# Splits moved from GpSimd to VectorE, new keys' probabilities gathered, one batch's keys loaded a stage earlier, and the end of the output stage cut finer

### Which function is being tuned?

```python
x = x + attn(conv(x, ..., length), w_qkv, w_dense)   # 32 query heads, 8 key heads, D = 128, causal
x = x + ffn(paged(x, Wq, Wk, Wv, Wo, ..., block_table, cache_len), lora_A, lora_B, W, bias, lora_weights)

# paged: 8 key heads, 4 query heads each; 16 pages of 32 cached keys and 32 new keys per batch
kc = k_cache[block_table].reshape(bsz, L, HK, D)
k_all, v_all = concatenate([kc, k]), concatenate([vc, v])        # 512 + 32 = 544 keys
valid = (arange(L) < cache_len) for cached keys, True for new keys
probs = softmax(where(valid, q @ k_all.T * SCALE, -1e30))
o = einsum('bhqk,bkhd->bqhd', probs, v_all)
y = einsum('bse,de->bsd', o, Wo)

# ffn: one product with W plus the LoRA terms
out = y @ (W + sum_n SCALE * lora_w[n] * lora_B[n] @ lora_A[n]).T + bias
```

### What was edited?

- In `gqa` VectorE makes the weights' remainders, in four pieces of each, at places between its other work; GpSimd has no work left there. The first half's exponentials and its normalisation come earlier in their engines' order, and the first head has an order of its own. The loads of the next stage's first weights are issued inside the last head.
- In `cached_attention` the new keys lie behind the cached ones in every step. ScalarE copies four heads' new probabilities into one tile, and TensorE turns them with one matmul where it had two. The new keys are loaded once per batch where they had been loaded twice.
- Queries and new keys of batch 0, and the cache lengths, are loaded in `cached_qkv`.
- In `output_ffn` the first half of the first head's input is split in four pieces, and TensorE waits for each. The last product is done in three passes, with its operands split by ScalarE and VectorE during the last head.

```diff
 C_CAUSAL = C_SPOS + 1
 C_KEYPOS = C_CAUSAL + S
-C_PART = C_KEYPOS + S + KEYS
...
+                    sp.wait_ge(w_lo_ready, EC * HK)
+                    sp.dma_start(weights.raw[:, 0, :, 0:E], w_next[:, :, 0:E]).then_inc(w_next_in, 16)
+                    sp.wait_ge(wd_lo_ready, G * HK)
+                    sp.dma_start(weights.raw[:, 1, :, 0:E], w_next[:, :, E:2 * E]).then_inc(w_next_in, 16)
+                else:
...
-            for slot, used in ((0, w_lo_ready), (1, wd_lo_ready)):
-                sp.wait_ge(used, HK)
-                sp.dma_start(weights.raw[:, slot, :, 0:E], w_next[:, :, slot * E:(slot + 1) * E]).then_inc(w_next_in, 16)
...
+            def split_next():
+                act.wait_ge(w_next_in, 16)
+                act.wait_ge(proj_done, VT + HK * QT)
+                nc.scalar.activation(w_hi[:, :, 0:E], w_raw[:, :, 0:E], ACT.Copy).then_inc(w_hi_ready, 1)
...
-                exponentials(k, 0)
-                if not last:
+                    if i == QT - 2:
+                        exponentials(k, 0)
+                if last:
+                    split_next()
+                else:
                     split_w(k + 1)
...
-                nc.scalar.activation(wd_hi[:, :, :], wd_raw[:, :, :], ACT.Copy).then_inc(wd_hi_ready, 1)
+                for c in range(G):
+                    nc.scalar.activation(wd_hi[:, c, :], wd_raw[:, c, :], ACT.Copy).then_inc(wd_hi_ready, 1)
...
-        @block.gpsimd
-        def _(pool):
-            def split_lo(k):
-                pool.wait_ge(w_hi_ready, k + 1)
-                nc.gpsimd.tensor_tensor(w_lo[:, :, :], w_raw[:, :, :], w_hi[:, :, :].bitcast(F32), ALU.subtract).then_inc(w_lo_ready, 1)
-
-            split_lo(0)
-
-            def body(k, first, last):
-                if not last:
-                    split_lo(k + 1)
-                pool.wait_ge(wd_hi_ready, k + 1)
-                nc.gpsimd.tensor_tensor(wd_lo[:, :, :], wd_raw[:, :, :], wd_hi[:, :, :].bitcast(F32), ALU.subtract).then_inc(wd_lo_ready, 1)
-
-            heads(body, pool)
-            pool.wait_ge(w_hi_ready, HK + 1)
-            nc.gpsimd.tensor_tensor(w_lo[:, :, 0:E], w_raw[:, :, 0:E], w_hi[:, :, 0:E].bitcast(F32), ALU.subtract).then_inc(w_lo_ready, 1)
...
+            def split_w(k, c):
+
+                cols = slice(0, 5 * D if not isinstance(k, int) or k < HK else E)
+                if c == 0:
+                    v.wait_ge(w_hi_ready, k + 1)
+                v.tensor_tensor(w_lo[:, c, cols], w_raw[:, c, cols], w_hi[:, c, cols].bitcast(F32), ALU.subtract).then_inc(w_lo_ready, 1)
+
+            def split_wd(k):
+                for c in range(G):
+                    v.wait_ge(wd_hi_ready, G * k + c + 1)
+                    v.tensor_tensor(wd_lo[:, c, :], wd_raw[:, c, :], wd_hi[:, c, :].bitcast(F32), ALU.subtract).then_inc(wd_lo_ready, 1)
+
             def body(k, first, last):
-                add = (lambda i: None) if first else (lambda i: add_out(k - 1, i))
+                if first:
+                    centre(k, 0)
+                    normalise(k, 0, first)
+                    centre(k, 1)
+                    for c in range(2):
+                        split_w(1, c)
+                    normalise(k, 1, first)
+                    for c in range(2, EC):
+                        split_w(1, c)
+                    for hf in range(2):
+                        split_values(k, hf)
+                    return
+                add = lambda i: add_out(k - 1, i)
+                split_wd(k - 1)
                 centre(k, 0)
+                normalise(k, 0, first)
                 add(0)
-                normalise(k, 0, first)
+                centre(k, 1)
                 add(1)
+                split_w(k + 1, 0)
                 add(2)
-                centre(k, 1)
+                normalise(k, 1, first)
                 add(3)
                 split_values(k, 0)
-                normalise(k, 1, first)
-                for i in range(EC, OT):
-                    add(i)
+                add(4)
+                split_w(k + 1, 1)
+                split_w(k + 1, 2)
+                add(5)
+                split_w(k + 1, 3)
+                add(6)
+                add(7)
+                if last:
+                    split_wd(k)
                 split_values(k, 1)
...
             v.memset(top[:, :, :], 0.0).then_inc(out_added, 2)
+            for c in range(EC):
+                split_w(0, c)
             heads(body, v)
...
-                if i == 0:
-                    pe.wait_ge(wd_lo_ready, k + 1)
...
                 for g in range(G):
+                    if i == 0:
+                        pe.wait_ge(wd_lo_ready, G * k + g + 1)
...
-            sp.dma_start(keys[:, j + 1, :, :].rearrange("p h s -> p (h s)"),
+            sp.dma_start(keys[:, j, :, :].rearrange("p h s -> p (h s)"),
                          k_pages[bass.ds(numbers[j], 1), :, :].rearrange("o d n -> (o d) n")).then_inc(done, 16)
 
+    def load_new(self, sp, b, queries, keys, done, qk):
+
+        mine = qk[bass.ds(b, 1), :, :].rearrange("o d n -> (o d) n")
+        sp.dma_start(queries, mine[:, HK * S:(HK + HQ) * S]).then_inc(done, 16)
+        sp.dma_start(keys[:, NPP, :, :].rearrange("p h s -> p (h s)"), mine[:, 0:HK * S]).then_inc(done, 16)
...
+                    if last and i == TT + 3:
+
+                        sp.wait_ge(x_kept, 16)
+                        sp.wait_ge(stored[0], 16 * ((m - 1) * PAIR // 4 + TT // 4 + 1))
+                        tables.load_new(sp, 0, x_res[:, 0, :], tables.keys_0, tables.kq_in_0, qk)
 
...
+        mask = sb("mask", [P, 2, KEYS])
+        probs = sb("probs4", [P, 8, KEYS])
+        probs_n = sb("probs4_n", [P, 2, NEW, S])
...
-        HAS = (slice(1, NPP + 2), slice(0, NPP + 1))
...
-        probs_of = lambda i: probs[:, i // 2 % 4, i % 2 * KEYS:(i % 2 + 1) * KEYS]
...
-                    mine = qk[bass.ds(b, 1), :, :].rearrange("o d n -> (o d) n")
-                    sp.dma_start(queries[:, slot, :], mine[:, KW:KW + HQ * S]).then_inc(done, 16)
-                    sp.dma_start(keys[slot][:, 0:NPP + 2:NPP + 1, :, :].rearrange("p n h s -> p n (h s)"), bc(mine[:, 0:KW], 1, [P, 2, KW])).then_inc(done, 16)
-                    if first and slot == 0:
-                        sp.dma_start(len_i[:, :], io["cache_len"].partition_broadcast(P)).then_inc(len_in, 16)
-                    else:
+                    if not (first and slot == 0):
+                        tables.load_new(sp, b, queries[:, slot, :], keys[slot], done, qk)
                         tables.load_keys(sp, numbers, range(NPP), keys[slot], done, k_pages)
...
-                nc.scalar.activation(k_hi[:, i % 2, :].rearrange("p (n s) -> p n s", s=S), keys[slot][:, HAS[i % 2], k, :], ACT.Copy).then_inc(k_hi_ready, 1)
+                nc.scalar.activation(k_hi[:, i % 2, :].rearrange("p (n s) -> p n s", s=S), keys[slot][:, :, k, :], ACT.Copy).then_inc(k_hi_ready, 1)
...
+            def gather_new(m, i):
+
+                if i % NEW == NEW - 1:
+                    q = i // NEW
+                    n = m * QUADS + q
+                    act.wait_ge(probs_ready, m * RB + i + 1)
+                    if not (isinstance(n, int) and n < 2):
+                        act.wait_ge(new_turned, n - 1)
+                    nc.scalar.activation(probs_n[:, q % 2, :, :], probs[:, q % 2 * NEW:(q % 2 + 1) * NEW, CACHE:KEYS],
+                                         ACT.Copy).then_inc(new_gathered, 1)
...
+                    step_of(m, i - 3, first, gather_new)
...
-            v.memset(pool_carrier[:, :], 1.0).then_inc(len_ready, 1)
-            v.wait_ge(len_in, 16)
-            v.tensor_copy(len_f[:, :], len_i[:, :]).then_inc(len_ready, 1)
-            v.wait_ge(len_ready, 2)
+            v.memset(pool_carrier[:, :], 1.0).then_inc(carrier_ready, 1)
+            v.wait_ge(tables.len_ready, 1)
...
-                    at = i % 2 * S + n * P
-                    mm = pe.transpose(p_turn[:, n, :], probs_of(i)[:, at:at + P], ident)
+                    mm = pe.transpose(p_turn[:, n, :], probs[:, i % 8, n * P:(n + 1) * P], ident)
                 mm.then_inc(turned, 1)
                 if i % NEW == NEW - 1:
 
-                    for a in range(2):
-                        mm = pe.matmul(p_val[2 * a * S:2 * (a + 1) * S, 0, P:2 * P], probs[:, (i // 2 - 1 + a) % 4, CACHE:CACHE + 2 * S], ident,
-                                       start=False, stop=True, skip_group_check=True)
-                    mm.then_inc(new_turned, 1)
+                    pe.wait_ge(new_gathered, m * QUADS + i // NEW + 1)
+                    pe.matmul(p_val[:, 0, P:2 * P], probs_n[:, i // NEW % 2, :, :].rearrange("p h s -> p (h s)"), ident,
+                              start=False, stop=True, skip_group_check=True).then_inc(new_turned, 1)
...
+
+        y_part = lambda o, i: o[:, halves[i // EC], :].rearrange("p b n -> p (b n)")[:, i % EC * E:(i % EC + 1) * E]
...
-                    sp.wait_ge(o_lo_ready, 2 * k + 2)
```

(112 more changed lines are left out.)

18 lines of the change are left out of this document (5 added, 13 removed).

### What does the profiler show before the change?

The page is one execution under the profiler, slowest core; times in us unless marked ns, Lnnn a source line. Parts: engine busy times, 40 slices in busy tenths (PEclk is TensorE's granted clock), DMA queues, the critical chain, the costliest instruction groups (busy, mean ns, idle before and its releaser), DMA issues. The chain is left out here.

```text
span 1788.3 us, 33957 instructions
## 1 busy us (share of the span) xinstructions
PE 1670.5 (93%) x10952; PEld 1416.0 (79%) x10952; DVE 1127.2 (63%) x2883; ACT 945.1 (53%) x2357; POOL 476.3 (27%) x388
## 2 busy tenths in 40 slices
PE   2895999999998899999969999999999999889999
PEld 2784777777876788888858999999999999777775
DVE  8405433443254647777758999999999989744442
ACT  3223222222322246666648888888888888622220
POOL 1012121212121235666532223323322322222210
PEclk9997999999999999999979999999999999989999
DMA  7521012101110244344559998898898989285401
GB/s 236 191 106 65 1 65 65 54 10 65 65 59 9 83 136 130 108 128 129 153 193 299 304 303 282 298 301 286 294 306 287 292 298 302 91 239 157 135 21 47
DMA packets 243355, 294.84 MB, mean 165 GB/s; under 512 B 18634, under 2 KB 186986, under 8 KB 243306
## 3 DMA queue, kind: packets, MB, share of 16 engines
q1 hardware_dynamic: 224874, 227.10, 39.2%
q0 software_dynamic: 18432, 67.12, 11.6%
HBM read 241.64 MB, written 50.41 MB: 163 GB/s over the span
## 5 line engine op out<-in xcount | busy, mean ns | idle before, releaser
L1479 PE MATMUL p_val<-probs_t,vals 128*128 128x128 f32 x2048 | 282.5, 281 | 1.2 <-ACT x_res L1347 1.2
L1479 PEld LDWEIGHTS p_val<-probs_t,vals 128*128 128x128 f32 x2048 | 249.5, 192 | 19.3 <-issue 12.6
L1409 DVE CUSTOM_DVE_ANT_0 probs<-p_score,mask 128x544 f32<-128x544 f32 x256 | 184.4, 720 | 48.8 <-issue 35.4
L1325 ACT ACTIVATE probs<-probs,low 128x544 f32<-128x544 f32 x256 | 190.7, 745 | 0.3
L1320 ACT ACTIVATE wo_hi<-keys 128x544 fp32r<-128x544 f32 x256 | 166.5, 651 | 35.9 <-PE p_score L452 34.6
L450 PE MATMUL p_score<-wo_hi,q_hi 128*128 128x288 f32 (+1 forms) x512 | 171.6, 335 | 13.5 <-DVE wo_lo L1397 13.1
L1397 DVE TENSOR_TENSOR wo_lo<-keys,wo_hi 128x544 fp32r<-128x544 f32 x256 | 183.3, 716 | 0.4 <-ACT wo_hi L1320 0.4
L450 PE MATMUL p_tile<-w_hi,y_hi 128*128 128x512 f32 x384 | 158.5, 413 | 4.7 <-PEq L463 2.4
L1459 PE MATMUL p_turn<-cst,probs 128*128 128x128 f32 x1024 | 155.4, 274 | 6.2 <-DVE probs L1418 3.6
L1418 DVE TENSOR_SCALAR probs<-probs,inverse 128x544 f32<-128x544 f32 x256 | 146.5, 572 | 9.1
L452 PE MATMUL p_tile<-w_hi,y_lo 128*128 128x512 f32 x384 | 152.2, 396 | 0.0
(11 more groups left out here) (204 smaller groups left out, 3699.1 us busy)
## 6 DMA issues: line engine op xcount, KB each, us to landing
keys<-in_k_pages SPq DMA_DIRECT2D x512, 128.0 KB, 4.4
qk_new<-stage SPq DMA_DIRECT2D x80, 256.0 KB, 2.3
x_res<-qk_new SPq DMA_DIRECT2D x32, 512.0 KB, 5.5
o_new<-x_res SPq DMA_DIRECT2D x32, 512.0 KB
w_raw<-in_w_vkq_t SPq DMA_DIRECT2D x12, 1024.0 KB, 5.5
w_raw<-in_w_qkv_t SPq DMA_DIRECT2D x10, 1024.0 KB, 8.4
toep<-kpad SPq DMA_DIRECT2D x32, 256.0 KB, 5.0
w_raw<-in_w_dense_t SPq DMA_DIRECT2D x8, 1024.0 KB, 5.4
```

Of the source, the lines that this page charges most:

```text
L1325: nc.scalar.activation(probs_of(i), probs_of(i), ACT.Exp, bias=low[:, i % 4:i % 4 + 1], scale=-1.0, accum_out=total[:, i % 4:i % 4 + 1]).t ...
L1409: v.tensor_tensor_reduce(out=probs_of(i), in0=score_at(i % 2, slice(0, KEYS)), in1=mask[:, i // HK, S - i % 2 * S:S - i % 2 * S + KEYS], s ...
L1479: mm = pe.matmul(p_val[:, h, 0:P], vals[:, slot, c, k * D:(k + 1) * D], probs_t[:, i % 2, c, :], start=(c == 0), stop=False, skip_group_ch ...
```

### How fast was the old version?

| what | value |
|---|---|
| time, median of 3 runs | 1793.94 us (1791.89 to 4222.58) |
| time of the profiled execution | 1790.3 us, span 1788.3 us |
| TensorE (PE) busy | 1670.5 us, 93% of the span |
| VectorE (DVE) busy | 1127.2 us, 63% |
| ScalarE (ACT) busy | 945.1 us, 53% |
| GpSimd (POOL) busy | 476.3 us, 27% |
| mean granted TensorE clock | 0.976 |

### What was predicted before the run?

TensorE, busy 93% of the span, was taken to bound the kernel. Savings of 16 + 4 + 7 + 3 + 3 = 33 us were to take 1794 us to about 1761, range 1742 to 1786.

### Did it help?

New time over old: 0.962, so faster.

The changed kernel takes 1724.34 us (median of 10 runs, 1721.65 to 1727.57); the kernel before, run on the same chip, takes 1793.34 us. The ratio is 0.962, with a 95% interval of 0.9609 to 0.9631: faster by 3.8%, or 69 us. Two of the ten runs of the kernel before, at 2786.85 and 4222.58 us, lie far above the other eight and are not in the ratio. The profiled execution has a span of 1720.2 us, where before it was 1788.3.

The account below looks back on a forecast made before the run.

Parts of the forecast that it names:

- the causal attention was counted at 16 us: Causal attention: GpSimd's wait goes, most of the 14.4 us and about half of the 18.9 us end; 16 us counted.
- paged attention at 4: Paged attention: one turning matmul for two removes some 10 us, against 64 more ScalarE copies; 4 us counted.
- the 14.4 us: Causal attention's dense product: TensorE's wait for VectorE's additions, mostly ended by earlier exponentials and additions right behind their tiles.
- 5.6 us alone: Causal attention's dense product: TensorE's wait for GpSimd's remainders, 5.6 us, claimed to go.
- half of 18.9: Causal attention's values: 18.9 us standing for VectorE's normalised probabilities, about half ended by the first head's new order.
- which gave 10 us: Paged attention: 64 groups at 0.44 us for two turning matmuls against 0.28 for one; some 10 us of TensorE work removed.
- The 6 us taken off for the added copies: Paged attention: 64 more copies on busy ScalarE, with TensorE waiting for them, set against some 10 us; 4 us counted.
- counted at 7 us: Before paged attention's first step: batch 0 loaded ahead removes ScalarE's wait of 7.4 us; 7 us counted.
- counted at 3 + 3 us: Output stage: pieces save 3 of 8.3 us waiting for first remainders; last product falls from 27.6 to 22.5, 3 remaining.
- the wait that the forecast had: Output stage's last product: a new wait for the last tile's remainder, taking one or two of the 5 us saved.

### Why was the prediction wrong?

The forecast was 1761 us with a range of 1742 to 1786; 1724 lies below it. Direction and places were right, two sizes were not: the causal attention was counted at 16 us and gave 39.9, paged attention at 4 and gave 16.1. These two make up 36.0 of the 36.7 us by which the forecast was off.

**The main cause of the measured gain: VectorE was held by GpSimd.** In the causal attention GpSimd made the weights' remainders with two subtractions per head, over 2560 and 2048 columns. Every VectorE instruction that reads two tensors of SBUF and started during one of them was held to its end. Most often this was the normalising product, which multiplies the probabilities by the inverse of their sum: it took 2.71 us on average before the change and 0.69 us after it. The additions behind it came late, and TensorE stood. Of the 69 us gained, 32 came from taking these subtractions off GpSimd: with the remainders alone given back to it the stage took 481.1 us against 448.9, 32.2 us more: 12.3 of waits for additions, 5.5 of waits for GpSimd's own late results, 2.4 of waits in the first head, and 12.0 of longer busy time at the lower clock that goes with the stalls. How much of the 12.0 belongs to which stall was not separated. Eight subtractions of GpSimd's that nobody waits for, added to the changed kernel, made the stage 10.7 us longer. The Trainium skill says in "SBUF — State Buffer", section "Who interferes with whom", that a VectorE instruction with two SBUF inputs contends with a GpSimd instruction that reads SBUF, that the port pair they share is an exclusive lock, and that the order of issue decides who blocks. The trace agrees with it: 5.36 us for the product that starts during a subtraction of 5.71 us, and 0.25 us, as everywhere else, for the reciprocal with one input that starts during the same subtraction.

**The causal attention was counted at 16 us and gave 39.9.** This is the step that failed, in its mechanism and in its size.

- The mechanism: the prediction took the 14.4 us in which TensorE waited for VectorE's additions as a matter of order, to be ended by "the earlier exponentials and the additions placed right behind their tiles", and GpSimd as the cause of 5.6 us alone, which is what the profile names. With the new order but GpSimd's remainders, 12.3 us of these waits were still there; with VectorE's remainders but the old order, 4.8; only both together ended them. For the stage, order is worth 8 us (488.8 to 481.1 with GpSimd's remainders, 456.9 to 448.9 with VectorE's), and the engine that makes the remainders 32. The mean duration of the normalising product, four times that of its neighbours of the same shape, shows the hold in the trace of before.
- The size: the terms named (5.6, most of 14.4, half of 18.9) come to about 27 us, and the prediction gives no reason for counting 16. TensorE's idle time fell by 42.1 - 13.6 = 28.5 us, 19.6 of it in the dense product and 8.9 before the values. So the waits ended in about the size named, but partly by luck, since order alone would have left most of the 14.4 standing. Of the 8.9 us, put to the first head's new order, the order alone gives 6.5 (18.9 to 12.4) and the move of the remainders alone 8.1 (18.9 to 10.8).

**The clock was put at nothing.** The other 11.4 of the 39.9 us came from the same 2753 TensorE instructions running faster, at a mean granted clock of 0.98 against 0.96. Before, the clock fell behind some of the stalls. In this view of before, around a stall of 1.79 us that ended at 267.9, the column before the last two is the clock:

```profile
246.00:266.10 20.10, 20.10 (x116) 16.05 (x114) 9.03 (x8) 5.15 (x6) 5.71 (x1) 1.00 0.00 0
267.90:272.00 4.10, 4.07 (x11) 3.20 (x12) 3.27 (x5) 0.63 (x1) 0.00 (x0) 0.58 0.00 0
```

TensorE ran at full clock up to the stall, then at 0.58 on average for 4.1 us, mostly at the lower of its two levels (1.2 of 2.4 GHz), and did 11 instructions; from 272.0 to 279.0 it was at 1.00 again. In the output stage, at full clock, 213 instructions of the same size took 50 us, by which 17 would have fitted. An equally long stall in another head was followed by a clock of 1.00, so not each one costs this. With GpSimd's remainders put back the stage's clock is 0.96 again and its busy time 447.3 us.

**Paged attention was counted at 4 us and gave 16.1.** The two matmuls that turn the new probabilities were sized by their busy time, 0.44 us against 0.28 for one, which gave 10 us. Put back alone they made the loop 20.8 us longer (630.9 against 610.1): with them a group of four steps takes 0.34 us more, 0.15 in the pair itself and some 0.1 us in the instructions on either side. The 6 us taken off for the added copies were not needed on that account: ScalarE's copy takes 0.30 us, and TensorE never waits for it in the steady loop, where it is busy without a gap.

**Loading batch 0's queries and new keys a stage earlier, counted at 7 us.** The wait before the first scores fell from 13.1 to 5.8 us as forecast; the stage shows 5.8 of these 7.3, since TensorE waits 1.6 us longer for ScalarE's copies of the value projections (3.8 against 2.2). Then the loop's first steps gave part of it back: TensorE now waits 2.8 us for the first values gathered from their pages, a wait that the kernel before did not have, probably because its queries came later. With the pair's 20.8 us taken off, the loop should have taken 605.4 us; it took 610.1, 4.7 more, and that wait is the largest part of it which the trace names. The rest stays open.

**The output stage, counted at 3 + 3 us**, gave 3.2 for the first input split in pieces and 5.6 - 2.3 = 3.3 for the last product in three passes, as forecast: the last product got 5.6 us shorter and the output products ahead of it 2.3 longer. Behind the 2.3 us stand two waits of 1.4 us. One is just before the last product, which starts 0.1 us after a remainder that VectorE makes behind the last tile's addition; the profile names no releaser for it, but it is the wait that the forecast had. The other it did not have: VectorE stood 8.4 us for the load of the bias, and the copies that free TensorE's output came after that.

### What carries over to other kernels?

Before a wait is put down to order, look at the mean duration of each instruction of the engine waited for: one that takes several times what its neighbours of the same shape take is itself being held, and the engine that holds it can be one that no wait names. Then add up the waits that are named, and give a reason for every microsecond that the count takes off them. GpSimd's long subtractions are cheap for GpSimd and dear for a VectorE with two-input work on the critical path; small pieces on VectorE cost 42 us of VectorE's time here and made the stage 32 us shorter. A small matmul on a part of the array should be priced by the start times of its neighbours, not by its own duration.

### What did the runs show of the hardware that was not expected?

- Eight GpSimd subtractions of 4.45 us that no engine depends on lengthened the kernel by 10.2 us. Among VectorE's instructions in that stage only the masking ones, which read two tensors of SBUF, got longer (2147 against 693 ns on average).
- Two float32 matmuls of 64 left columns each took longer together than one of 128: 0.37 against 0.22 us to the next start, and some 0.1 us at each side. Half width and the second matmul were not tested apart.
- A stall of TensorE of 1.79 us was in one head followed by 4.1 us at a mean clock of 0.58, and in another by none.
